# Two embedding features of the last 256 samples fetched by products, and a new order of TensorE's work

**Trace summary.** How to read it: one execution, slowest core, us unless ns; L and a number is a source line. 1 busy time by engine, 2 the same in 40 slices (tenths; PEclk the granted TensorE clock), 3 DMA queues, 4 the chain that set the end, 5 groups by cost and what they waited for, 6 DMA issues and landing times.

```text
span 469.5 us, 11728 instructions
## 1 busy us (share of the span) xinstructions
PE 417.1 (89%) x4210; PEld 392.8 (84%) x4210; DVE 338.4 (72%) x777; ACT 223.7 (48%) x727; POOL 396.2 (84%) x553
## 2 busy tenths in 40 slices
PE   0766969989999989998799969999699988999898
PEld 0766869889999979898798969999698978988786
DVE  5897897986888677885597657876678855956260
ACT  3853654536553535455254443545254552536152
POOL 7899999899989998998998998899899899899600
PEclk9988997999999989999899999999899998999999
DMA  7992225122212312231212312222122212121100
GB/s 213 263 227 83 78 80 168 51 75 77 78 44 79 83 39 86 74 82 43 80 45 74 87 40 80 51 77 74 45 82 74 83 43 80 41 80 41 35 2 0
DMA packets 20046, 36.82 MB, mean 78 GB/s; under 512 B 8109, under 2 KB 10677, under 8 KB 19994
## 3 DMA queue, kind: packets, MB, share of 16 engines
q0 software_dynamic: 8704, 17.84, 14.3%
q1 hardware_dynamic: 11290, 18.28, 13.7%
HBM read 36.09 MB, written 0.01 MB: 77 GB/s over the span
## 4 chain that ended last, share of the span: by engine, by line
POOL 55%; issue 28%; PE 6%; DMA 3%; ACT 3%; DVE 2%; SPq 1%; POOLq 1%; DVEq 0%; ACTq 0%
POOL rows L414 29%; POOL y_wide L403 25%; DMA vecs<-in_tbl 3%; PE turn_ps L489 2%; PE dots_ps L473 1%; DVE inter L889 1%; POOLq L402 1%; ACT dots_ps L686 1%; SPq L297 1%; PE turn_ps L554 1%; PE mlp_ps L563 1%; DVE onehot L836 1%; ACT t_hi L679 1%; PE dots_ps L554 1%; DVE t_lo L853 1%
## 5 line engine op out<-in xcount | busy, mean ns | idle before, releaser
L414 POOL DMA_INDIRECT rows<-in_tbl,idx_sb x272 | 261.9, 963 | 45.6 <-POOL y_wide L403 43.7
L836 DVE TENSOR_TENSOR onehot<-ids_sb,late_ps 125x1024 fp32r<-125x1024 int32 (+2 forms) x154 | 167.3, 1143 | 8.2 <-DMA ids_sb<-in_ids_by_round 4.5
L889 DVE COPY_PREDICATED inter<-mask,dots_ps 27x48 f32<-27x48 int32 x496 | 103.1, 208 | 63.0 <-ACT inter L703 44.2
L403 POOL MEMSET y_wide<- 64x448 f32 x272 | 134.2, 493 | 0.2
L703 ACT COPY inter<-dots_ps 27x64 f32<-27x64 f32 x496 | 99.4, 200 | 67.0 <-PE dots_ps L473 54.5
L473 PE MATMUL dots_ps<-vecs 128*64 128x54 f32 x1984 | 117.3, 224 | 1.5 <-ACT vecs L672 0.9
L473 PEld LDWEIGHTS dots_ps<-vecs 128*64 128x64 f32 x1984 | 113.3, 139 | 5.8 <-issue 2.1
L489 PE MATMUL turn_ps<-onehot,t_hi 125*128 125x256 f32 x378 | 103.6, 309 | 13.6 <-DVE vecs L652 10.3
L489 PE MATMUL turn_ps<-onehot,t_lo 125*128 125x256 f32 x378 | 98.3, 295 | 0.0
L489 PEld LDWEIGHTS turn_ps<-onehot,t_hi 125*128 125x128 f32 x378 | 77.5, 205 | 18.5 <-issue 8.5
L489 PEld LDWEIGHTS turn_ps<-onehot,t_lo 125*128 125x128 f32 x378 | 77.5, 205 | 0.2
(11 more groups left out here) (86 smaller groups left out, 371.8 us busy)
## 6 DMA issues: line engine op xcount, KB each, us to landing
ids_sb<-in_ids_by_round SPq DMA_DIRECT2D x25, 384.0 KB
rows<-in_tbl,idx_sb POOLq DMA_INDIRECT x272
vecs<-in_tbl SPq DMA_DIRECT2D x8, 448.0 KB
rows<-in_r_dense_features SPq DMA_DIRECT2D x16, 64.0 KB
h_sb<-in_W_top_laid SPq DMA_DIRECT2D x2, 512.0 KB
vecs<-in_tbl SPq DMA_DIRECT2D x1, 560.0 KB
w_sb<-in_W_top SPq DMA_DIRECT2D x1, 512.0 KB
vecs<-in_tbl SPq DMA_DIRECT2D x8, 52.0 KB
```

What stands on the lines that cost most here:

```text
L403: pool.memset(unread, 0.0).then_inc(pauses_made, 1)
L414: nc.gpsimd.indirect_dma_start(out=rows[v % 2][:, s, :], out_offset=None, in_=tables[f - 1][:, :], in_offset=bass.IndirectOffsetOnAxis(ap= ...
L836: dve.tensor_tensor(part_buffer(k, h)[0:KP, 0:n], home.rearrange("p (o r) -> p o r", o=1).to_broadcast([KP, n, R]), row_of[KT[k]][0:KP, a: ...
L889: dve.copy_predicated(inter_of(u, q, g, a, n), mask[g * 32:g * 32 + N, a:a + n].rearrange("p (j s) -> p j s", s=1).to_broadcast([N, n, QS] ...
```

**Timings so far.**

| What | us |
|---|---|
| median of 3 runs (lowest to highest) | 471.15 (470.2 to 472.88) |
| the profiled execution's own time | 471.37 |
| its span | 469.5 |
| TensorE matmul busy (share of span) | 417.1 (89%) |
| GpSimd busy | 396.2 (84%) |
| VectorE busy | 338.4 (72%) |
| ScalarE busy | 223.7 (48%) |
| mean granted TensorE clock, share of full speed | 0.967 |

**Reference program.**

```python
e = jnp.stack([tbl_0[ids[:, 0]], tbl_1[ids[:, 1]], ..., tbl_25[ids[:, 25]]], axis=1)
combined = jnp.concatenate([dense[:, None, :], e], axis=1)           # [2048, 27, 128]
interactions = jnp.einsum('bnd,bmd->bnm', combined, combined)
z = jnp.concatenate([dense, interactions[:, _TRIU_I, _TRIU_J]], axis=1)
h = jnp.concatenate([z, dense], axis=1)
h = jnp.maximum(h @ W_top1 + b_top1, 0.0)                            # 607 x 512
h = jnp.maximum(h @ W_top2 + b_top2, 0.0)                            # 512 x 256
y = h @ W_top3                                                       # 256 x 1
```

**Patch.** Features 22 and 25 (tables of 1250 rows) are no longer gathered for tiles 14 and 15: their tables are loaded and split near the end, compared and fetched by products, as the items are, in the last step. From the fourth round's step on (`soon`), items 3 and 4 of the next round are fetched ahead of the second tile's transposes of groups 2 to 4 and not after them, with 8 fillers before group 4. In the last step `layer2(i, 0, 1)` and `layer3(i, 0)` go behind the last dots, of the fillers 32 become 6, and the 14 of `end_of_layers` become none. The dots' weights are 59 columns wide and not 64. GpSimd's last four tiles and the whole of SyncE's program are written out and not in a loop. Cut to its core:

```diff
+ADDED = (22, 25)
...
 
 
+        FROM = 3
+
+        def soon(i, r):
+            return i * 2 + r >= FROM
...
+                turns += [("item", n + 1, 1), ("item", n + 1, 2), ("rows", 2 * n + 1, 0), ("rows", 2 * n + 1, 1)]
+                if n >= FROM:
+                    turns += [("item", n + 1, 3), ("item", n + 1, 4)]
+                turns += [("rows", 2 * n + 1, k) for k in range(2, NG)]
             else:
                 turns += [("item", 1, 0), ("item", 1, 1), ("rows", 1, 0), ("rows", 1, 1), ("item", 1, 2)]
                 turns += [("rows", 1, k) for k in range(2, NG)]
-            turns += [("item", n + 1, k) for k in range(3, X)]
-        turns += [("rows", 2 * ROUNDS - 2, k) for k in range(NG)] + [("rows", 2 * ROUNDS - 1, k) for k in range(NG)]
+            turns += [("item", n + 1, k) for k in range(5 if n >= FROM else 3, X)]
+        turns += [("rows", 2 * ROUNDS - 2, k) for k in range(NG)] + [("item", ROUNDS - 1, X + e) for e in range(len(ADDED))] + [("rows", 2 * ROUNDS - 1, k) for k in range(NG)]
         turn_of = {turn: n for n, turn in enumerate(turns)}
...
+        def gathered_of(tile, k):
+
+            return [s for s in groups[k] if tile not in LAST_TILES or ORDER[s] not in ADDED]
...
                 sp.dma_start(w2_sb[:], w2.rearrange("(m p) n -> p m n", p=P)).then_inc(mlp_w_in, 16)
 
+            def load_added(i, e):
+
+                sp.wait_ge(onehot_used, halves_made(i, 0, 2 + e))
+                src = tables[ADDED[e] - 1].rearrange("(p t) d -> p (t d)", t=LONG)
+                for a, b in ((0, 112), (112, KP)):
+                    sp.dma_start(t_added[a:b, e * LONG * D:(e + 1) * LONG * D], src[a:b]).then_inc(added_in[e], 16)
+
+            def load_ids_added(i):
+
+                sp.wait_ge(compared, halves_made(i, 0) + H0[2 * NB])
+                sp.dma_start(ids_sb[ids_place(1, 0)][:, 0:len(ADDED), :].rearrange("p k n -> p (k n)"),
+                             ids_added[:, :].to_broadcast([P, len(ADDED) * R])).then_inc(ids_added_in, 16)
+
...
                 pool.sem_inc(tiles_begun, 1)
                 for k, group in enumerate(groups):
                     for s in group:
-                        if ORDER[s]:
+                        if ORDER[s] and not (static(i) and s not in gathered_of(i * 4 + v, k)):
                             f = ORDER[s]
                             nc.gpsimd.indirect_dma_start(
                                 out=rows[v % 2][:, s, :], out_offset=None, in_=tables[f - 1][:, :],
                                 in_offset=bass.IndirectOffsetOnAxis(ap=idx[v][:, s - 1:s].bitcast(U32), axis=0),
                             ).then_inc(gathered[v % 2][k], 16)
-                            pause(i, v, s - 1)
+                            left_out = len([f for f in ORDER[:s] if static(i) and i * 4 + v in LAST_TILES and f in ADDED])
+                            pause(i, v, s - 1 - left_out)
...
                     pe.wait_ge(vecs_by_dve, end // 2)
                     if v % 2 == 0:
-                        pe.wait_ge(fetched, items_made(i, v // 2))
+                        pe.wait_ge(fetched, items_made(i, v // 2) + (len(ADDED) if i * 4 + v in LAST_TILES else 0))
                     if first:
                         pe.wait_ge(pads_zero, 2)
                 if place is last_dots_ps:
 
-                    pe.wait_ge(fetched, items_made(i, v // 2))
+                    pe.wait_ge(fetched, items_made(i, v // 2) + len(ADDED))
...
                 for h in range(2):
                     for n in range(QS):
                         b = u * UNITS * 2 * QS + h * 2 * QS + n * 2
-                        last = pe.matmul(place[h * 64:h * 64 + 64, n, 0:PAIR],
-                                         vs[:, b:b + 2, :].rearrange("p b f -> p (b f)"), vs[:, b:b + 2, 0:N],
+
+                        last = pe.matmul(place[h * 64:h * 64 + NP + N, n, 0:PAIR],
+                                         vs.rearrange("p b f -> p (b f)")[:, b * NP:b * NP + NP + N], vs[:, b:b + 2, 0:N],
                                          start=True, stop=True)
                     last.then_inc(dots_done, 1)
...
                                              stop=(t == KT[k] - 1 and part is t_lo))
+                    last.then_inc(onehot_used, 1)
+
+            def fetch_added(i, e):
+                before = halves_made(i, 1) + e * len(ADDED_PARTS)
+                turn = turn_of["item", ROUNDS - 1, X + e]
+                bank = turn_ps[turn % 3][:, 0:R]
+                pe.wait_ge(lo_made, split_count(N_PIECES + e))
+                for h, (a, n) in enumerate(ADDED_PARTS):
+                    pe.wait_ge(compared, before + h + 1)
+                    if h == 0:
+                        pe.wait_ge(*taken(turn - 3))
+                    for t in range(a, a + n):
+                        for part in (t_hi, t_lo):
+                            last = pe.matmul(bank, part[0:KP, e * LONG + t, :], onehot[(before + h) % RING][0:KP, t - a, :],
+                                             start=(t == 0 and part is t_hi),
+                                             stop=(t == LONG - 1 and part is t_lo))
                     last.then_inc(onehot_used, 1)
 
...
                         pe.matmul(end_ps[m], w[:, JG, m * P:(m + 1) * P], x[:, JG, :], start=(n == 0), stop=False)
-                stay_busy(mlp_ps[1], 14)
+                layer3(i, 0, first_h2_sb)
...
@@ -607,10 +669,20 @@
                     transpose_rows(i, v + 1, (0, 1))
                     layer1(*prev, 2)
                     layer1(*prev, 3)
-                transpose_rows(i, v + 1, (2, 3, 4))
-                fetch(i, r, 3)
+                if soon(i, r):
+                    fetch(i, r, 3)
+                    fetch(i, r, 4)
+                transpose_rows(i, v + 1, (2, 3))
+                if soon(i, r):
+
+                    pe.wait_ge(*taken(turn_of["rows", i * 4 + v + 1, 4] - 3))
+                    stay_busy(bank_of("rows", i * 4 + v + 1, 4), 8)
+                transpose_rows(i, v + 1, (4,))
+                if not soon(i, r):
+                    fetch(i, r, 3)
                 dots(i, v + 1, 0)
-                fetch(i, r, 4)
+                if not soon(i, r):
+                    fetch(i, r, 4)
                 if prev:
                     layer2(*prev, 0)
                 fetch(i, r, 5)
@@ -625,7 +697,9 @@
 
             def last_step(i):
                 transpose_rows(i, 2, range(NG))
+                fetch_added(i, 0)
                 layer1(i, 0, 0)
+                fetch_added(i, 1)
                 dots(i, 2, 0)
                 layer1(i, 0, 1, 2)
                 dots(i, 2, 1)
@@ -634,20 +708,19 @@
                 transpose_rows(i, 3, (2,))
                 layer2(i, 0, 0)
 
-                stay_busy(row_ps, 32)
+                stay_busy(row_ps, 6)
                 transpose_rows(i, 3, (3,))
-                layer2(i, 0, 1)
                 stay_busy(row_ps, 4)
                 transpose_rows(i, 3, (4,))
                 dots(i, 3, 0)
                 dots(i, 3, 1, last_dots_ps)
-                layer3(i, 0)
+                layer2(i, 0, 1)
                 end_of_layers(i)
 
...
-            def rectify2(i, r, *ms):
+            def copy_added(i, e):
+                act.wait_ge(onehot_used, halves_made(i, 1) + (e + 1) * len(ADDED_PARTS))
+                nc.scalar.copy(vecs[1][:, :, :, ORDER.index(ADDED[e])],
+                               bank_of("item", ROUNDS - 1, X + e)[:, 0:R].rearrange("p (t b) -> p t b", t=2)).then_inc(fetched, 1)
+
+            def rectify2(i, r, *ms, h2_sb=h2_sb):
...
@@ -776,10 +857,18 @@
                 else:
                     split(DENSE_W)
                 split_input(i, v)
+                if soon(i, r):
+                    copy_fetched(i, r, 3, 4)
                 take_vectors(i, v + 1, 3)
-                copy_fetched(i, r, 3)
+                if not soon(i, r):
+                    copy_fetched(i, r, 3)
+                if now == (PASSES - 1, 0):
+                    split(N_PIECES)
+                    split(N_PIECES + 1)
                 take_products(i, v + 1, 0)
-                copy_fetched(i, r, 4, 5)
+                if not soon(i, r):
+                    copy_fetched(i, r, 4)
+                copy_fetched(i, r, 5)
                 take_products(i, v + 1, 1)
                 copy_fetched(i, r, 6)
                 if prev:
@@ -791,7 +880,9 @@
 
             def last_step(i):
                 take_vectors(i, 2, 0, 2, 4)
+                copy_added(i, 0)
                 rectify1(i, 0, 0)
+                copy_added(i, 1)
                 take_products(i, 2, 0)
                 rectify1(i, 0, 1, 2)
                 take_products(i, 2, 1)
@@ -802,9 +893,9 @@
                 act.wait_ge(*taken(turn_of["rows", i * 4 + 3, 0]))
                 split_dense(i, 3)
                 take_vectors(i, 3, 3)
-                rectify2(i, 0, 0, 1)
                 take_products(i, 3, 0)
                 take_products(i, 3, 1, last_dots_ps)
```

(110 more changed lines are left out.)

**Predicted.** GpSimd's gathers were taken to pace the kernel, with TensorE having to be ready at the end. Of 6.4 us saved, 5 would arrive and the tail keep its length: 471.15 - 5 = about 466.2 us, range 464.2 to 468.8.

**After the run.** Run time stayed within half a per cent, down by 0.42%.

The changed kernel takes 469.39 us (median of 8 runs, 468.02 to 469.61); the kernel before took 470.69 us in its 8 runs (469.64 to 472.88). The ratio is 0.9958, 95% interval 0.9942 to 0.9974: faster by 0.4%, about 1.3 us. 466.2 us had been forecast, so three quarters of the gain is missing. The profiled execution has a span of 467.3 us, against 469.5.

The account below looks back on a forecast made before the run.

Parts of the forecast that it names:

- Four gathers less are worth 6.4 us, so the last row lands at 437.5 us: GpSimd's end: two gathers fewer in each of tiles 14 and 15, 1.605 us each, put the last row at about 437.5.
- GpSimd waits for nobody, so reordering the other engines changes nothing there: GpSimd's gathers: reordering, 59 weight columns and earlier rounds by themselves shorten nothing, since GpSimd does not wait.
- TensorE must be ready when the last row lands, and would have its last dots at 440: TensorE's last stretch: last dots at about 440, not 444.99, so 5 us of the 6.4 arrive.
- the 20 products of an added feature: TensorE near the end: 40 products added in all, 0.12 us each, 4.7 us, plus some wait for their copies.
- Fetching two items in the wait for rows: TensorE: items 3 and 4 fetched in waits up to 389.25 us bring it 3 to 4 us earlier into the last stretch.
- the start of tile 14's last transposes: TensorE in the last stretch: it waits for tile 14's last rows, expected at about 413 us.
- The tail keeps its length: After the last dots: layers 2 and 3 (2.5 us) stand where layer 3 and 14 fillers stood (2.7 us).
- The rival that was named: Added VectorE work delays merges of tiles 13 and 14; last dots 3 us later, 474 us; slower by over 0.5%: 0.04.

**Why the prediction was wrong.**

**Four gathers less are worth 6.4 us, so the last row lands at 437.5 us.** The price of a gather was right for undisturbed ones: they follow each other by 1.603 to 1.606 us. The landing was not: the last gather started at 437.57 us and its row landed 2.50 us later, at 440.07. With the two features gathered again and the rest of the change kept, the last gather started 5.8 us later, at 443.35; the kernel took 4.9 us longer, about 1.5 us of it because TensorE's granted clock was 0.50 and not 1.00 in the last dots.

**GpSimd waits for nobody, so reordering the other engines changes nothing there.** This is the step that failed, and the main cause of the small gain. GpSimd waits for no semaphore, but a gather that starts while VectorE subtracts two operands that both lie in SBUF is held until that subtract is nearly over. The time of the gathers above 0.95 us summed to 2.32 us in the kernel before and to 5.85 us in the changed one: 3.5 us of the 6.4 were given back. 0.95 us of it comes from the two new subtracts that split the added tables (gathers of 1.50 and 1.36 us in place of 0.95). Most of the rest comes from the subtracts of 0.69 us that make the low part of the layers' input (x_lo). After 120 us these met a gather's start twice in the kernel before (0.23 us in sum) and six times in the changed one (2.46 us), as VectorE's work stands at other moments against the gathers there. With the two features gathered again they still held six gathers by 2.4 us, so this part comes with the rest of the change and not with the features. Which piece of the rest moves the subtracts was tried for one piece only: SyncE's program in a loop again left the last gather where it was (437.43 us). With these subtracts cut to 128x32 in 11 tiles the long gathers at them vanished, the last gather started 1.8 us earlier, the last dots 1.2 us, and the ratio to the kernel before was 0.9911 (on another chip) and not 0.9958. With VectorE's compares reading both operands from SBUF, where they had read one from PSUM, 75 of the 83 gathers that started inside a compare took 1.0 us or more (none of 107 before that edit), the last gather came 49 us later and the kernel took 521.5 us.

**TensorE must be ready when the last row lands, and would have its last dots at 440.** They came at 443.06 us. Some terms were sized well: the 20 products of an added feature took 2.4 us, as reckoned. Fetching two items in the wait for rows brought TensorE to tile 14 at 412.88 us instead of 415.15, 2.3 us earlier and not 3 to 4. Mis-sized was the start of tile 14's last transposes, reckoned at about 413.3 us and measured at 417.14. Of these 3.8 us, 2.7 us are the rows (the gather of the last of them started at 413.54 and not at 410.8, as gathers had been held), and 1.1 us is VectorE, whose added compares stood ahead of the copy that frees the PSUM bank. VectorE's own work up to there hung on late rows too: in the chain of waits it follows tile 13's last row, which TensorE took up at 391.07 us, 1.8 us later than before. With the copy put first the kernel took 1.1 us less than with the added compares first, though the gathers were also held a little less in that order. From the transposes on the chain was about as long as reckoned: 7.8 us to tile 14's dots and 18.2 us more to the last dots. TensorE came to the last row 2.2 us after it had landed (442.28 against 440.07); with 32 of the 40 added products left out the last dots came 2.0 us earlier and the kernel took 466.0 us.

**The tail keeps its length.** Nearly right: from the last transposes to the end it took 25.5 us before and 25.0 us after. Of this half microsecond, 0.2 us lie between the last transposes, which are one fewer, and the dots, and 0.14 us in the first 35 dots with their narrower weights (1.92 us and not 2.06).

**The sum, with what was measured:** -6.4 us for four gathers, +3.5 us of gathers held, +2.2 us of TensorE behind the last row, -0.5 us of tail: -1.2 us. The medians differ by 1.3 us. The spans of the two profiled executions differ by 2.2 us, as the undisturbed gathers followed each other a little faster in that of the changed kernel (1.603 against 1.606 us, 0.9 us over all of them). The rival that was named, added work on VectorE holding up TensorE, was real, by a copy and not by the merges, and with 1.1 us it was too small to turn the sign.

**What to carry to other kernels.**

- An engine that waits for no semaphore can still be held. Before calling a paced queue undisturbed, list the durations of its instructions and look what VectorE runs at each long one; an average hides it (974 ns against 963 ns here).
- Where indirect gathers pace a kernel, keep one input of VectorE's two-input instructions in PSUM, or place those with both in SBUF where no gather starts. A change elsewhere moves them against the gathers: here that gave back 2.2 us (2.46 against 0.23 us).
- When work is moved from the pacing engine to others near the end, put copies that free a buffer ahead of the added work (1.1 us here).

**What the runs showed of the hardware that was not expected.**

- The seven traces in which the compares read one operand from PSUM hold 50 gathers of 1.2 us or more. Every one of them started inside a VectorE subtract of two SBUF operands and ended 0.82 to 0.84 us after it. Conversely, every gather that started inside such a subtract was held, but for those with less than 0.2 us of it left and three that started within 0.02 us of the start of one.
- GpSimd's memsets between the gathers took 0.46 to 0.51 us in every trace, also with 85 long gathers beside them.
- With the two features gathered again, TensorE's granted clock was 0.50 for the first of the last dots, after 3.45 and 2.04 us of idle time with 8 transposes between them. 35 dots took 3.43 us there and 1.92 us in the changed kernel.
- A wait of about 2 us at one and the same place (ahead of tile 14's last transposes) was followed by a granted clock of 1.00 in two profiled executions (waits of 2.01 and 2.11 us) and by one of 0.50 in two others (1.99 and 2.17 us), which cost about 1.5 us each: tile 14's 64 dots took 5.02 us in one of them and 3.47 us otherwise. With the wait cut to 1.02 us the one profiled execution kept 1.00.
